# First keys turned into place on TensorE in quarters, and four heads' queries ahead of the rest

### What does this kernel compute?

```python
proj = quant4(x) @ ternary_weight(Wqkv_w).T + Wqkv_b          # x: 1 x 4096 x 256
q = proj.reshape(B, N, h, dk).transpose(0, 2, 1, 3)            # 16 heads of 16
k = proj.reshape(B, h, N, dk); v = proj.reshape(B, h, N, dk)   # a head's keys are 256 tokens' rows
q, k = rotary(q, N), rotary(k, N)
att = jnp.einsum('bhnr,bhmr->bhnm', q @ U, k @ U) / math.sqrt(dk)
y = (jax.nn.softmax(att, axis=-1) @ v).transpose(0, 2, 1, 3).reshape(B, N, d)
x = _layernorm(x + quant4(y) @ ternary_weight(Wo_w).T)
h = silu(tlin(x, w1, s1)) * tlin(x, w2, s2)                    # 256 -> 1024
h = gelu(tlin(h, h1, s3)); h = gelu(tlin(h, h2, s4))           # 1024 -> 1024
out = _layernorm(x + tlin(h, w3, s5))                          # 1024 -> 256
```

### Which lines change?

A token's projection has sixteen columns of 16 values, each one key of its head. The first eight columns of the first group (half of its keys, pairs 0 to 15) are no longer turned, split, stored and loaded. Their rotated values are laid out three times (low, high, high, and a row of the constant shift) in `rot3`, and TensorE turns them straight to the rows that KSL wants; ScalarE copies these to KSL in four pieces (KD), two ahead of the attention and two in it. They are rotated in two quarters of four columns and a half of eight. Of the queries, four heads are rotated first (`rotate_few_queries`) and turned alone (QH); the others are rotated by VectorE at units 16 and 38 rather than by GpSimd ahead of the attention. The second group's queries are computed in place too (Q0, 1). XT, PR and the rotation of later groups stand at other units, the warming matmuls of the attention's start are gone, the shift rows of KSL are filled by three DMAs rather than by GpSimd's eight memsets, and the SyncE queue has a new order.

```diff
 TURN = {g: n for n, g in enumerate([OWN, *range(G)])}
-BEFORE = [(XT, 0, OWN), (PR, 0, OWN), (PR, 1, OWN), (XT, 0, 0), (PR, 0, 0), (PR, 1, 0), (KT_, 0, 0), (QT_, 0, OWN),
-          (Q0, 0, OWN), (KT_, 1, 0), (QT_, 1, OWN), (XT, 0, 1), (QG, 0, OWN), (QS, 0, OWN)]
...
-            10: (XT, 0, 2), 11: (PR, 0, 2), 12: (PR, 1, 2)}
-for _g in range(2, G):
+BEFORE = [(XT, 0, OWN), (PR, 0, OWN), (PR, 1, OWN), (XT, 0, 0), (PR, 0, 0), (PR, 1, 0), (QH, 0, OWN), (Q0, 0, OWN),
+          (KD, 0, 0), (KD, 1, 0)]
+BANKS_BEFORE = (7, 0, 1, 2, 3, 4, 5, 2, 5, 7)
+FEW = 4
+FIRST_PARTS = ((0, 4), (4, 8), (8, 16))
+SETUP_AT = {0: (KD, 2, 0), 1: (KD, 3, 0), 2: (KT_, 1, 0), 3: (XT, 0, 1), 4: (PR, 0, 1), 5: (PR, 1, 1), 8: (KT_, 0, 1),
+            10: (KT_, 1, 1), 11: (Q0, 1, OWN), 13: (XT, 0, 2), 14: (PR, 0, 2), 15: (PR, 1, 2), 19: (KT_, 0, 2), 20: (QT_, 0, OWN),
+            21: (QG, 0, OWN), 22: (QS, 0, OWN), 23: (FO, 0, 0), 24: (KT_, 1, 2), 27: (XT, 0, 3), 29: (PR, 0, 3),
+            30: (PR, 1, 3), 35: (KT_, 0, 3), 37: (KT_, 1, 3), 38: (FO, 0, 1), 40: (QT_, 1, OWN), 41: (QG, 1, OWN),
+            42: (QS, 1, OWN), 43: (XT, 0, 4), 44: (PR, 0, 4), 45: (PR, 1, 4), 50: (KT_, 0, 4), 52: (KT_, 1, 4)}
+DIRECT_AFTER = {0: 1, 3: 2, 6: 3}
+HIGH_AFTER = 1
+ROTATE_AT = {5: [(1, 0), (1, 1)], 15: [(2, 0), (2, 1)], 30: [(3, 0)], 32: [(3, 1)], 46: [(4, 0)], 49: [(4, 1)]}
+QUERIES_AT = {16: 0, 38: 1}
+QUANTISE_AT = {10: 2, 24: 3, 37: 4, 52: 5}
+ROUND_FIRST_AT = 2
+for _g in range(5, G):
     _at = UNITS * (_g - 1)
+    SETUP_AT[_at - 9], SETUP_AT[_at - 8], SETUP_AT[_at - 7] = (XT, 0, _g), (PR, 0, _g), (PR, 1, _g)
+    ROTATE_AT[_at - 7] = [(_g, 0), (_g, 1)]
     SETUP_AT[_at + 1], SETUP_AT[_at + 2] = (KT_, 0, _g), (KT_, 1, _g)
-    if _g > 2:
-        SETUP_AT[_at - 7], SETUP_AT[_at - 6], SETUP_AT[_at - 5] = (XT, 0, _g), (PR, 0, _g), (PR, 1, _g)
-for _g in range(1, G):
+    if _g + 1 < G:
+        QUANTISE_AT[_at + 2] = _g + 1
...
-        def rotate_queries(pool):
-            s = Steps(pool, pool_r)
-            pool.wait_ge(tables_in, 16 * 6)
-            pool.wait_ge(setup_read, USE[PR, 1, OWN] + 1)
+        def rotate_queries(v, s, i):
+            h = slice(i * H // 2, (i + 1) * H // 2)
+            mine = qown[:, :, h, :]
+            v.wait_ge(setup_full, USE[(QS, 0, OWN) if i else (Q0, 1, OWN)] + 1)
+            for row, op in ((alpha[:, 0, :], ALU.mult), (bias[:, :], ALU.add)):
+                s.did(v.tensor_tensor(mine, mine, row.rearrange("p (h f) -> p h f", f=DK)[:, h, :].unsqueeze(1).to_broadcast(
+                    [P, TQ, H // 2, DK]), op))
...
+            cos, sin = (rotq[:, k, :, :].unsqueeze(2).to_broadcast([P, TQ, H // 2, HALF]) for k in range(2))
+            t = products_of(TPQ, 0)
+            rotary_products(v, s, t, mine, cos, sin)
+            rotary_sums(v, t, qrot[:, :, h, :], qrot_ready)
...
+        def rotate_few_queries(v, s):
...
+                v.wait_ge(setup_full, USE[PR, i, OWN] + 1)
+                for t in range(2):
+                    ins = v.scalar_tensor_tensor(qfew[:, 2 * i + t, :, :].rearrange("p h f -> p (h f)"),
+                                                 bank_of(USE[PR, i, OWN])[:, t * D:t * D + FEW * DK],
+                                                 ma[:, 2, 2 * i + t:2 * i + t + 1], alpha[:, 0, 0:FEW * DK], ALU.mult, ALU.mult)
+                ins.then_inc(few_read, 1)
+            v.wait_ge(few_read, 2)
+            s.did(v.tensor_tensor(qfew, qfew, bias[:, 0:FEW * DK].rearrange("p (h f) -> p h f", f=DK).unsqueeze(1).to_broadcast(
+                [P, TQ, FEW, DK]), ALU.add))
+            s.settle()
+            cos, sin = (rotq[:, k, :, :].unsqueeze(2).to_broadcast([P, TQ, FEW, HALF]) for k in range(2))
+            rotary_products(v, s, few_products, qfew, cos, sin)
+            rotary_sums(v, few_products, qfew_rot, few_ready)
+        def high_parts(act, n):
+            c = slice(*FIRST_PARTS[n])
+            act.wait_ge(rot_ready, 2 * n + 2)
+            for k in (1, 2):
+                act.copy(rot3[:, :, c, k * DK:(k + 1) * DK], rot[:, :, c, :]).then_inc(hi_saved, 1)
+        def low_parts(v, n):
+            c = slice(*FIRST_PARTS[n])
+            v.wait_ge(rot_ready, 2 * n + 2)
+            v.wait_ge(hi_saved, 2 * n + 1)
+            v.tensor_tensor(rot3[:, :, c, 0:DK], rot[:, :, c, :], rot3[:, :, c, DK:2 * DK].bitcast(F32),
+                            ALU.subtract).then_inc(lo_ready, 1)
+        def rotate_first_keys(v, s, n, between=lambda: None):
+            c = slice(*FIRST_PARTS[n])
+            width = c.stop - c.start
+            projected = xq[:, TURN[0] % 2, :, :].rearrange("p t (c f) -> p t c f", f=DK)[:, :, c, :]
+            added = bias[:, :].rearrange("p (c f) -> p c f", f=DK)[:, c, :].unsqueeze(1).to_broadcast([P, TQ, width, DK])
+            mine = V17[:, 0:TQ, c, 0:DK]
+            v.tensor_tensor(mine, projected, added, ALU.add).then_inc(proj_saved, 1)
+            between()
+            v.wait_ge(proj_saved, n + 1)
+            if n == 2:
+                v.wait_ge(setup_full, USE[QH, 0, OWN] + 1)
+            t = [part[:, :, c.start % 8:c.start % 8 + width, :] for part in products_of(TP, n // 2)]
+            rotary_products(v, s, t, mine, rotk[:, 0, :, c, :], rotk[:, 1, :, c, :])
+            rotary_sums(v, t, rot[:, :, c, :], rot_ready)
...
+            elif what == KD:
+                if i % 2 == 0:
+                    pe.wait_ge(rot_set, 1)
+                    pe.wait_ge(hi_saved, i + 2)
+                    pe.wait_ge(lo_ready, i // 2 + 1)
+                for k in range(4):
+                    for e in range(GH):
+                        ins = pe.matmul(bank[64 * e:64 * e + 64, k * P:(k + 1) * P],
+                                        rot3[:, 2 * e + k % 2, 2 * i + k // 2, :].bitcast(F32), ident[:, :], start=True, stop=True,
+                                        tile_position=(0, 64 * e))
+            elif what == QH:
+                pe.wait_ge(few_ready, 2)
+                for k in range(TQ):
+                    ins = pe.matmul(bank[0:FEW * DK, k * P:(k + 1) * P], qfew_rot[:, k, :, :].rearrange("p h f -> p (h f)"),
+                                    ident[:, :], start=True, stop=True)
...
+            elif what == PR:
+                to = qown[:, :, :, :].rearrange("p t h f -> p t (h f)")
+                act.wait_ge(few_read, i + 1)
+                for t in range(2):
+                    ins = act.activation(to[:, 2 * i + t, :], bank[:, t * D:(t + 1) * D], ACT.Copy,
+                                         scale=maxima_of(g)[:, 2, 2 * i + t:2 * i + t + 1])
+                ins.then_inc(scaled, 1)
+            elif what == QH:
+                r = slice(0, FEW * DK)
+                act.copy(qT[r, 0, :], bank[r, :]).then_inc(qT_copied, 1)
+                act.activation(qabs[r, 0, :], bank[r, :], ACT.Abs).then_inc(qT_copied, 1)
             elif what == Q0:
                 act.copy(QSL[:, 0, :], bank).then_inc(q_high, 1)
+            elif what == KD:
+                act.copy(KSL[:, 0, i * QW:(i + 1) * QW], bank).then_inc(k_direct, 1)
...
-                    quantise(v, s, g + 1)
             elif what == QG:
                 v.tensor_copy(qhl[:, 0, i, :], bank).then_inc(q_high, 1)
-                v.wait_ge(q_high, i + 2)
+                v.wait_ge(q_high, i + 3)
                 v.tensor_tensor(qhl[:, 1, i, :], bank, qhl[:, 0, i, :].bitcast(F32), ALU.subtract).then_inc(setup_read, 1)
-                v.wait_ge(setup_read, use + 1)
...
             elif what == QT_:
-                v.wait_ge(qT_copied, 2 * i + 2)
+                v.tensor_copy(qT[:, i, :], bank).then_inc(qT_copied, 1)
+                v.wait_ge(qT_copied, 2 * i + 3)
+                v.scalar_tensor_tensor(qabs[:, i, :], qT[:, i, :], -1.0, qT[:, i, :], ALU.mult, ALU.max).then_inc(qT_copied, 1)
+                v.wait_ge(qT_copied, 2 * i + 4)
...
+        def store_direct_keys(eng):
+            eng.wait_ge(k_direct, 4)
+            for e in range(GH):
+                eng.dma_start(KSD[0, 0, :, 0:2 * DK, e * 256:(e + 1) * 256].rearrange("c f k -> f c k"),
+                              KSL[64 * e:64 * e + 2 * DK, 0, :].bitcast(F32).rearrange("f (c k) -> f c k", c=H // 2)).then_inc(k_out[0], 16)
...
         def scores_pe(pe, pair):
             g, kt = divmod(pair, KT)
-            if kt % 16 == 0:
-                pe.wait_ge(k_in[g % 2][kt // 16], 64 * (g // 2 + 1))
-            if kt == 0 and g in (1, G // 2):
+            if g == 0 and kt < KT // 2:
+                if kt % 4 == 0:
+                    pe.wait_ge(k_direct, kt // 4 + 1)
+            elif kt % 16 == 0:
+                pe.wait_ge(k_in[g % 2][kt // 16], 64 * (g // 2 + (g % 2 or kt // 16)))
...
         def attend_pe(pe):
-            tokens = qTb[:, 1, 0:QW // P, :].rearrange("p a b -> p (a b)")
-            keep_warm(pe, MISC, tokens, 5)
             for pair in range(SLOTS):
...
                 g, unit = divmod(n, UNITS)
                 for pair in (2 * n, 2 * n + 1):
```

(182 more changed lines are left out.)

148 lines of the change are left out of this document (79 added, 69 removed).

### What did one profiled run look like?

One profiled execution on the slowest core, in us unless ns is written; L12 is line 12 of the kernel. 1 busy time (PEld: TensorE's weight loads), 2 busy tenths in 40 slices (PEclk: granted clock), 3 DMA queues, 4 the chain that ended last, 5 costly groups with the idle time before them and its releaser, 6 DMA issues.

```text
span 403.0 us, 6184 instructions; the slowest of 8 cores (399.2 to 403.0 us)
## 1 busy us (share of the span) xinstructions
PE 364.0 (90%) x2296; PEld 167.5 (42%) x2296; DVE 227.9 (57%) x488; ACT 277.6 (69%) x324; POOL 40.8 (10%) x52
## 2 busy tenths in 40 slices
PE   1645898999999999999999999999986999999993
PEld 1422332323333323323324333223223688888883
DVE  5788377365465365267376172005669695775445
ACT  1503399699999999999899999999982541211230
POOL 8098000000000000000000000600023000000000
PEclk9985699899999999999999999999996999999998
DMA  7303665957957906916903923999139400000001
GB/s 205 103 0 102 140 154 199 141 154 191 144 136 169 186 15 161 171 39 156 205 12 108 154 57 87 175 298 328 56 104 270 162 2 0 2 2 0 3 3 55
DMA packets 30512, 46.84 MB, mean 116 GB/s; under 512 B 2700, under 2 KB 21164, under 8 KB 30474
## 3 DMA queue, kind: packets, MB, share of 16 engines
q1 hardware_dynamic: 27114, 34.63, 39.9%
q0 software_dynamic: 3216, 11.67, 9.9%
q10 hardware_dynamic: 144, 0.07, 0.1%
HBM read 31.90 MB, written 14.45 MB: 115 GB/s over the span
## 4 chain that ended last, share of the span: by engine, by line
PE 71%; DVE 12%; DMA 7%; ACT 4%; issue 2%; SPq 2%; DVEq 0%; ACTq 0%
PE PS L600 26%; PE PS L592 18%; PE PS L766 14%; PE PS L749 4%; DMA KSD<-khl 3%; ACT PB L641 3%; PE PS L409 2%; PE PS L432 2%; PE PS L400 2%; DMA xg<-in_x 2%; DMA QSD<-W 2%; DVE TP L339 2%; PE PS L395 1%; DMA W<-in_Wqkv 1%; ACT xq L1173 1%
## 5 line engine op out<-in xcount | busy, mean ns | idle before, releaser
L641 ACT ACTIVATE PB<-PS 128x1024 f32<-128x1024 f32 x256 | 238.5, 1076 | 16.8 <-PE PS L592 16.7
L600 PE MATMUL PS<-PB,values 128*17 128x512 f32 x1024 | 135.4, 600 | 1.6 <-ACT PB L641 0.9
L592 PE MATMUL PS<-QSL,KSL 49*128 49x512 f32 x512 | 100.8, 463 | 0.1
L592 PEld LDWEIGHTS PS<-QSL,KSL 49*128 49x128 f32 x512 | 42.4, 185 | 117.5 <-ACT PB L641 115.1
L814 ACT ACTIVATE hf_r<-PS,s 128x512 f32<-128x512 f32 x16 | 10.8, 689 | 45.8 <-PE PS L766 45.8
L600 PEld LDWEIGHTS PS<-PB,values 128*17 128x17 f32 x1024 | 17.1, 95 | 36.2 <-issue 30.4
L766 PE MATMUL PS<-hidden_b_r,h_r 128*128 128x512 f32 x128 | 29.3, 390 | 0.0
L766 PE MATMUL PS<-hidden_a_r,h_r 128*128 128x512 f32 x128 | 29.2, 389 | 0.0
L707 POOL DMA_DIRECT2D w_r<-in_mlp x6 | 3.4, 575 | 251.9 <-DMA KSD<-khl 215.4
L468 DVE SCALAR_TENSOR_TENSOR xq<-PS,mx,alpha 128x256 f32<-128x256 f32 x32 | 13.9, 480 | 23.5 <-PE PS L400 23.5
L766 PEld LDWEIGHTS PS<-hidden_a_r,h_r 128*128 128x128 f32 x128 | 24.0, 188 | 5.0
(11 more groups left out here) (138 smaller groups left out, 322.4 us busy)
## 6 DMA issues: line engine op xcount, KB each, us to landing
KSD<-khl SPq DMA_DIRECT2D x32, 256.0 KB
KSL<-KSD SPq DMA_DIRECT2D x32, 256.0 KB, 6.3
h_r<-in_mlp POOLq DMA_DIRECT2D x16, 512.0 KB, 14.9
VSD<-values SPq DMA_DIRECT2D x8, 544.0 KB, 10.3
xg<-in_x SPq DMA_DIRECT2D x8, 512.0 KB, 8.2
KSL<-KSD SPq DMA_DIRECT2D x32, 128.0 KB, 7.7
w_r<-in_mlp POOLq DMA_DIRECT2D x6, 512.0 KB, 12.1
QSD<-qhl SPq DMA_DIRECT2D x4, 256.0 KB
```

The costliest lines, as they stand in the source:

```text
L592: ins = pe.matmul(PS[:, 2 * slot + e, :], KSL[r, key_slot, kt % 16 * P:(kt % 16 + 1) * P], QSL[r, g, :], start=True, stop=True, tile_posit ...
L600: ins = pe.matmul(ACC[i * 32:i * 32 + VW, :], V17[:, TQ * g + 2 * e + odd, unit, :], probs[odd][:, e * QW:(e + 1) * QW], start=unit == 0, ...
L641: act.activation(PB[:, pair % RING, :], PS[:, slot:slot + 2, :].rearrange("p a b -> p (a b)"), ACT.Exp).then_inc(probs_ready, 1)
```

### How long did it take before?

| | before |
|---|---|
| median of 3 runs | 406.61 us |
| profiled execution, its own time | 404.84 us |
| its span (slowest core; all cores 399.2 to 403.0) | 403.0 us |
| TensorE / ScalarE / VectorE / GpSimd busy | 364.0 / 277.6 / 227.9 / 40.8 us |
| first score matmul / first exponential | 47.13 / 47.82 us |
| exponentials begun by 90.0 us, of 256 | 40 |
| granted TensorE clock in 20 to 30 / 30 to 40 / 40 to 50 / 50 to 60 us | 0.85 / 0.50 / 0.63 / 1.00 |
| a turn (L409, four transposes) / the product of four heads' queries (L413) at 62 to 66 us | 0.66 / 1.12 us |
| the sums of absolute queries (L416) at 70.3 us | 0.40 us |
| ScalarE idle before exponentials, all / before the one at 72.7 us | 16.7 / 2.36 us |

### What did the forecast say?

TensorE, with ScalarE level beside it, was taken to bound the attention, and latency the chain ahead of it. Terms: -10 + 4.4 + 2 - 3 = -6.6 us, giving 400.0 us, range 392.5 to 406.0.

### Faster or slower?

Change in run time: +4.0%.

The kernel with the change takes 422.11 us (median of 4 runs, 421.44 to 422.74) against 407.06 us before on the same chip: 1.0398 times the time before, 95% interval 1.0351 to 1.0446. It is slower by 15 us, although its first exponential starts 17 us earlier.

The account below looks back on a forecast made before the run.

Parts of the forecast that it names:

- An earlier start: Before the attention: first exponential at about 30 us, 18 us earlier, with the first keys' store and load gone.
- Most of the lead lost at the keys that go through DRAM: Pairs 16 to 31: keys still go through DRAM; seventeenth exponential at about 53 us, before near 62.9; 10 us left.
- VectorE makes TensorE wait about 2 us more at units 19 to 24: Units 19 to 24: VectorE, now rotating queries too, makes TensorE wait about 2 us more where set-up steps crowd.
- 3 us of idle time given back at 64 to 73 us: ScalarE around 64 to 73 us: idle stretches shrink by 3 us, as the first rounding no longer stands there.
- 4.4 us more TensorE work in the attention: TensorE, attention: about 4.4 us for two query turns (0.66 each), product (1.12), sums (0.40), second group's query product (1.5).
- The strongest way to the other side: Early attention: slow clock, second key half near 60 us, VectorE's queue stalling TensorE: 412 us; slower by over 1% had 0.09.

### Why was the prediction wrong?

The prediction was 400.0 us (392.5 to 406.0) with 0.76 on faster; the kernel takes 422.11 us against 407.06, and 0.09 stood on slower.

**The main cause, shown by runs: VectorE's in-order queue.** The change takes the remaining queries' rotation off GpSimd and puts it on VectorE, within the attention, and puts the rotation of keys ahead of the copy of the sums at unit 15. TensorE then stands still for 5.8 us at unit 16 (for the copy) and for 3.8 us at unit 40 (for the rotated queries), and its matmuls take longer for a few us behind each; the exponentials fall back by 6.6 us at either place. With the copy put first, and the two query rotations moved from units 16 and 38 to units 13 and 33, the ratio to the kernel before falls from 1.0398 to 1.0093: 12.4 us of the loss of 16 us that the ratio stands for. Nothing is computed less in that kernel. Moving the second rotation alone gave 5.8 us; putting the copy first alone gave 1.5 us, not clear of noise, because the same queue then held up unit 20 by 3.5 us. The Trainium skill, "PSUM — Partial Sum Buffer", Engine vs sequencer instructions, calls VectorE's queue "strict FIFO"; the traces agree, the copy begins at 85.93 us, right after rotations that it doesn't need, though its input was ready some 5.7 us before.

**An earlier start: right.** Said was about 30 us for the first exponential; it starts at 30.6 us on core 1, and at 30.4 to 33.3 us over the eight cores.

**Most of the lead lost at the keys that go through DRAM: right in kind, too small.** Said was 53 us for the seventeenth exponential, 10 us of lead kept; it starts at 56.5 us against 62.7, 6.2 us kept. The rotation was done when it was said (36.7 us for 36.5), and the way from the split through DRAM to the scores took about what was said (14 us for 13 to 15). But the turn between them stood in TensorE's program at unit 2 and came at 40.8 us, so the split began at 41.5 us instead of 39. Two waits of TensorE are in the stretch: 2.0 us for the rounding of group 1, which stands at unit 2 in VectorE's queue, and 4.2 us at pair 16, put down to the loads. In the kernel with the copy first and the rotations at units 13 and 33, taking the wait for these keys away (the scores use the first half's keys) gave 3.8 us.

**VectorE makes TensorE wait about 2 us more at units 19 to 24: this is the step that failed.** The mechanism was named, but sized at 2 us and at one place. At units 16 and 40 it cost 12 us: the exponentials fall back by 13.1 us there, of which 1.2 us stay when the second rotation is moved away, and moving the work within the queue won 12.4 us back. The order within a unit wasn't followed to its end: at unit 15 the diff's loop rotates the keys (2 x 2.9 us) before it copies the sums, and TensorE can't begin the next group's sums without that copy. And ahead of the turn at unit 40 VectorE has rounding (3.5 us), output and queries (3.7 us) to do, 8.0 us of queue from 133.9 us on, while TensorE reaches that turn 4.3 us after that.

**3 us of idle time given back at 64 to 73 us: failed.** From exponential 17 to 33 it takes 20.0 us against 20.3 before on core 1. The idle stretch behind the first rounding is gone, others (1.55 us at 59.1, 0.65 at 61.7, 0.99 at 70.7) took its place; the first two stand behind the wait for the keys from DRAM, where the sums take 1.91 and 1.81 us instead of 1.05. The idle time itself was read on the slowest core: before, these sixteen exponentials took only 17.7 us on four of the eight cores, so that there was less to give back.

**4.4 us more TensorE work in the attention: too small, as the direct keys were left out.** Between the first and the last exponential (core 1) TensorE's groups sum to 281.2 us against 268.2: 7.9 us for moved steps (direct keys 3.1, queries' products 3.5, query turns and others the rest, less 1.2 of warming matmuls that went), and 5.1 us because the same sums and scores run longer, 138.2 + 101.5 against 134.3 + 100.3. The five steps that were counted as 4.4 us measured about 5.2; the direct keys (3.1) weren't in the sum. Nor are they free: in units 0 to 2 nothing hides them, and ScalarE copies only the first of the four pieces ahead of the first exponential, the others between exponentials. In the kernel with the copy first, the rotations at units 13 and 33 and no wait at pair 16 the first sixteen exponentials still take 20.4 to 24.1 us, against 14.9 to 15.1 before. This and a few small waits fit why that kernel only equals the one before (1.0000) though it starts some 15 us earlier; that part is read from the traces, no run took the added work away.

**The strongest way to the other side** was given as 412 us, from a slow clock without warming matmuls, keys landing near 60 us and the crowded queue. The queue came and had most of the weight. The keys came back by 55.7 us on core 1, in between. The granted clock was 0.83 in 30 to 40 us and 1.00 in 40 to 50 us there (0.67 and 0.84 on core 7); what the start's clock costs was not tested. Even this way was 10 us short.

### What carries over to other kernels?

When work moves to an engine that is half idle, write down that engine's program order around each step another engine waits for, to the statement: what counts is not its busy share but how many us stand in front of the copy, split or turn that frees a bank. Taking one such wait away often only uncovers the next in the same queue, so put the moved work where the queue is empty, and test the edits together as well as alone. And an earlier start is worth nothing by itself if the engine that bounds the stage has to do the moved work within it: here 17 us of lead met 7.9 us of added TensorE work, 5.1 us by which the same matmuls took longer, and 18.5 us more of waits.

### What did the runs show of the hardware?

A stop of TensorE cost more than itself. After standing still for 5.8 us it took 1.91 us for eight sum matmuls that take 1.05 us otherwise, for two units; the granted clock of 80 to 90 us was 0.74 (of 2.4 GHz, with 1.2 GHz as the lower level) and 1.00 in the kernel before. The exponentials fell back by 6.6 us for the stop of 5.8. For the stop of 3.8 us they fell back by 6.6 us with it and by 1.2 without it (the second rotation moved to unit 33), so it cost some 5.4 us.

GpSimd's work slowed VectorE's down, by a factor that depends on what VectorE does. With the queries' rotation moved to GpSimd within the attention, four scalings with one input took 4.19 us beside GpSimd's two-input work, 1.14 us alone; in the kernel before, four products with two inputs took 3.98 us beside it (at 23.3 us) and 1.43 us without it (at 32.5 us). GpSimd lost less: its sums of products took 0.79 and 0.90 us beside VectorE's two-input work and 0.73 and 0.72 us without it. The Trainium skill, "SBUF — State Buffer", Who interferes with whom, has the two engines share one port pair, for which a two-input operation of VectorE contends with a GpSimd instruction that reads SBUF, and which a scaling (tensor_scalar) in a two-port mode holds for the whole instruction. The traces agree in that both kinds were slowed.
